# A decoder block's mixer: terms ordered by distance, and a grouped sum replaced by three additions of halves

**Profiler page.** One profiled execution on the slowest core, in us unless ns is written; L12 is line 12 of the kernel. 1 busy time (PEld: TensorE's weight loads), 2 busy tenths in 40 slices (PEclk: granted clock), 3 DMA queues, 4 the chain that ended last, 5 costly groups with the idle time before them and its releaser, 6 DMA issues.

```text
span 1012.2 us, 16736 instructions
## 1 busy us (share of the span) xinstructions
PE 886.8 (88%) x5125; PEld 683.9 (68%) x5126; DVE 617.1 (61%) x1845; ACT 325.0 (32%) x912; POOL 306.3 (30%) x346
## 2 busy tenths in 40 slices
PE   3989998999999987699998895957999999999991
PEld 3877777777777865466655563647787878787870
DVE  6676877687785866399999999965222222222220
ACT  3463645454454554011111221310222222222220
POOL 4100100000100000466666652213345444544421
PEclk9998999899898986799999997975999999999996
DMA  9000000000000060255665652988266676534326
GB/s 343 7 2 1 2 1 3 0 0 0 0 2 1 2 250 1 99 201 200 243 216 212 212 202 118 321 304 337 52 165 183 162 218 173 118 72 74 62 41 186
DMA packets 34194, 121.14 MB, mean 120 GB/s; under 512 B 4256, under 2 KB 4256, under 8 KB 33440
## 3 DMA queue, kind: packets, MB, share of 16 engines
q1 hardware_dynamic: 25408, 100.07, 27.2%
q0 software_dynamic: 8736, 20.45, 10.5%
HBM read 78.75 MB, written 45.96 MB: 123 GB/s over the span
## 4 chain that ended last, share of the span: by engine, by line
PE 56%; DVE 30%; issue 8%; ACT 2%; POOL 1%; DMA 1%; DVEq 1%; POOLq 0%; ACTq 0%
PE ps L1178 15%; PE ps L1441 15%; PE ps L1461 10%; DVE QX L977 7%; DVE terms L967 5%; DVE terms L969 5%; PE ps L1235 4%; PE ps L1248 3%; PE ps L1434 2%; DVE terms L971 2%; DVE sc L855 2%; PE ps L1188 1%; PE ps L1452 1%; PE ps L1262 1%; ACT sc L658 1%
## 5 line engine op out<-in xcount | busy, mean ns | idle before, releaser
L1340 PE MATMUL ps<-kv,strip 128*128 128x320 f32 x640 | 180.8, 439 | 15.7 <-DVE terms L971 15.0
L1441 PE MATMUL ps<-whl,xgTh 128*128 x624 | 169.6, 354 | 3.2 <-DVE xgTl L1131 1.6
L1340 PEld LDWEIGHTS ps<-kv,strip 128*128 128x128 f32 x640 | 120.4, 192 | 76.1 <-issue 24.8
L1441 PEld LDWEIGHTS ps<-whl,xgTh 128*128 128x128 f32 x624 | 109.0, 191 | 21.6 <-issue 21.6
L658 ACT ACTIVATE sc<-sc,nm 128x128 f32<-128x128 f32 (+1 forms) x256 | 112.8, 445 | 22.5 <-DVE nm L843 22.2
L1461 PE MATMUL ps<-wd,guT 128*128 (+1 forms) x234 | 107.1, 593 | 0.8 <-DVE guT L1140 0.8
L1441 PE MATMUL ps<-whl,xgTl 128*128 x312 | 101.3, 325 | 0.0
L1138 DVE COPY guT<-ps 128x256 f32<-128x256 f32 x39 | 16.6, 425 | 135.7 <-PE ps L1452 135.7
L465 POOL TENSOR_TENSOR rs<-ve,mhalf 128x2 f32<-128x2 f32 x16 | 11.4, 712 | 267.1 <-DVE ve L806 267.1
L1235 PE MATMUL ps<-kT,qT 32*128 32x128 f32 (+1 forms) x512 | 70.6, 366 | 15.5 <-DVE mx L839 15.5
L524 POOL TENSOR_TENSOR kv<-cx 128x1280 f32 (+1 forms) x32 | 74.3, 2333 | 23.2 <-PE ps L1340 22.7
(11 more groups left out here) (172 smaller groups left out, 1657.4 us busy)
## 6 DMA issues: line engine op xcount, KB each, us to landing
whl<-split_weights SPq DMA_DIRECT2D x32, 704.0 KB, 5.8
split_weights<-xhi SPq DMA_DIRECT2D x16, 704.0 KB, 3.2
split_weights<-xlo SPq DMA_DIRECT2D x16, 704.0 KB, 5.2
strip<-kern_rows SPq DMA_DIRECT2D x32, 256.0 KB, 4.6
cx<-ctx_rev SPq DMA_DIRECT2D x1, 6144.0 KB, 18.1
wd<-w_down SPq DMA_DIRECT2D x8, 768.0 KB, 11.2
xraw<-w_up SPq DMA_DIRECT2D x8, 704.0 KB, 4.2
xraw<-w_gate SPq DMA_DIRECT2D x8, 704.0 KB, 4.1
```

Of the source, the lines that this page charges most:

```text
L1340: mm = pe.matmul(convolved(r)[:, B * lo:B * lo + B, 0:PAIRS], strip[:, r, P * (lo - m):P * (lo - m) + P], kv[:, r, B * m:B * m + B, :], st ...
L1441: mm = pe.matmul(ps[:, bank_w, 0:F], rows[:, r % 2, c, :], whl[:, bass.ds(e, 1), m, part, F * c:F * c + F].squeeze(1), start=(c == 0 and i ...
```

**Timings so far.**

| what | value |
|---|---|
| time, three runs | 1013.92 us median (1012.62 to 1014.06) |
| the profiled execution's own time; its span | 1013.98 us; 1012.2 us |
| busy share of the span: PE, VectorE (DVE), ScalarE (ACT), GpSimd (POOL) | 88%, 61%, 32%, 30% |
| mixer loop on VectorE: first product starts, last sum ends | 429.85 us, 627.07 us |
| a head: that stretch by 32 | 6.16 us |
| window 480 to 520 us, busy: PE, DVE, POOL | 36.12, 37.90, 25.85 us |
| granted PE clock in that window | 1.00 |
| GpSimd: kv product of a head; xlo of every second head | 2.33 us; 3.18 us |
| start of DVE's products and sum in one head | 472.96, 474.40, 475.76; 476.57 us |

**Reference program.**

```python
x = x + attention(layernorm(x))
x = x + mixer(ctx, ctx, layernorm(x), ssm_kernel, D, 8)
x = x + experts(layernorm(x))

def mixer(k, v, q, ssm_kernel, D, head_dim):        # 32 heads of 8 channels, 8 batches, L = 512
    kv = einsum('bhil,bhjl->bijhl', k_, v_)         # k and v are the same ctx here
    y = causal convolution of kv along L with ssm_kernel[h]
    out = y + kv * D[h]
    out = einsum('bijhl,bhil->bjhl', out, q_)
```

**Patch.** The 40 products of a head are laid out distance first, channel second, on GpSimd's side, in PSUM and in the terms. The terms' rows are eight wide and eleven (`SPOT`) apart; the eight rows are summed by adding the lower four rows to the upper four, then two to two, then one to one, each an ordinary addition of two SBUF operands. The grouped sum (`tensor_reduce` over the innermost axis) goes.

```diff
-SPILL = MIRROR * MD
-TERMS = (MD + MIRROR) * MD
+SPOT = MD + MIRROR
+TERMS = MD * SPOT
...
-                pool.tensor_tensor(kv[:, r, :, :].rearrange("p n (i d) -> p n i d", d=DIAGS),
-                                   c[:, :, 0:MD].unsqueeze(3).to_broadcast([P, EC * B, MD, DIAGS]),
-                                   windows(c, [[MW * MH, EC * B], [1, MD], [1, DIAGS]]),
+                pool.tensor_tensor(kv[:, r, :, :].rearrange("p n (d i) -> p n d i", d=DIAGS),
+                                   c[:, :, 0:MD].unsqueeze(2).to_broadcast([P, EC * B, DIAGS, MD]),
+                                   windows(c, [[MW * MH, EC * B], [1, DIAGS], [1, MD]]),
                                    ALU.mult).then_inc(kv_ready, 1)
...
-                dve.tensor_tensor(spots(0, [[MD, MD], [1, DIAGS]]), y,
-                                  windows(q, [[MW, EC * B], [1, MD], [1, DIAGS]]), ALU.mult)
-                dve.tensor_tensor(spots(MD + DIAGS, [[MD, MD], [MD + 1, MIRROR]]), y[:, :, :, 1:1 + MIRROR],
-                                  q[:, :, 0:MD].unsqueeze(3).to_broadcast([P, EC * B, MD, MIRROR]), ALU.mult)
-                dve.tensor_tensor(spots(DIAGS - 2 * MD, [[MD, MIRROR], [MD + 1, MIRROR]]),
-                                  y[:, :, MD - MIRROR:MD, 1:1 + MIRROR],
-                                  q[:, :, MD - MIRROR:MD].unsqueeze(3).to_broadcast([P, EC * B, MIRROR, MIRROR]),
+                dve.tensor_tensor(spots(0, 0, [[SPOT, DIAGS], [1, MD]]), y,
+                                  windows(q, [[MW, EC * B], [1, DIAGS], [1, MD]]), ALU.mult)
+                dve.tensor_tensor(spots(DIAGS, 1, [[SPOT + 1, MIRROR], [1, MD]]), y[:, :, 1:1 + MIRROR, :],
+                                  q[:, :, 0:MD].unsqueeze(2).to_broadcast([P, EC * B, MIRROR, MD]), ALU.mult)
+                dve.tensor_tensor(spots(DIAGS, 1 - MIRROR, [[SPOT + 1, MIRROR], [1, MIRROR]]),
+                                  y[:, :, 1:1 + MIRROR, MD - MIRROR:MD],
+                                  q[:, :, MD - MIRROR:MD].unsqueeze(2).to_broadcast([P, EC * B, MIRROR, MIRROR]),
                                   ALU.mult).then_inc(y_read, 1)
                 dve.wait_ge(y_read, h + 1)
                 carry()
-                dve.tensor_reduce(mixer_rows(h), spots(0, [[MD, MD], [1, MD]]), AX.X, ALU.add).then_inc(mixed, 1)
+                half = MD // 2
+                dve.tensor_tensor(spots(0, 0, [[SPOT, half], [1, MD]]), spots(0, 0, [[SPOT, half], [1, MD]]),
+                                  spots(half, 0, [[SPOT, half], [1, MD]]), ALU.add).then_inc(halved, 1)
+                dve.wait_ge(halved, 2 * h + 1)
+                carry()
+                half = MD // 4
+                dve.tensor_tensor(spots(0, 0, [[SPOT, half], [1, MD]]), spots(0, 0, [[SPOT, half], [1, MD]]),
+                                  spots(half, 0, [[SPOT, half], [1, MD]]), ALU.add).then_inc(halved, 1)
+                dve.wait_ge(halved, 2 * h + 2)
+                carry()
+                dve.tensor_tensor(mixer_rows(h), spots(0, 0, [[1, MD]]), spots(1, 0, [[1, MD]]),
+                                  ALU.add).then_inc(mixed, 1)
```

More of the change, by code:

```diff
@@ L121, in decoder_block @@
         qe = at("qe", [P, 2, EC * B, MW], 64)
-        terms_at = at("terms", [P, SPILL + EC * B * TERMS], 148)
+        terms_at = at("terms", [P, EC * B * TERMS], 148)
         kern_sb = at("kern_sb", [MH, KPAD], 180)
@@ L250, in decoder_block @@
         y_full, y_read, mixed = sem("y_full"), sem("y_read"), sem("mixed")
+        halved = sem("halved")
         x2T_full, x2_ready = sem("x2T_full"), sem("x2_ready")
@@ L955, in contract, with spots @@
             def contract(h, r):
-                y = convolved(r)[:, :, 0:PAIRS].rearrange("p n (i d) -> p n i d", d=DIAGS)
+                y = convolved(r)[:, :, 0:PAIRS].rearrange("p n (d i) -> p n d i", d=DIAGS)
                 q = qe[:, r % 2, :, :]
                 z = terms_at[:, :]
-                def spots(start, dims):
-                    return windows(z, [[TERMS, EC * B]] + dims, SPILL + start)
+                def spots(row, at, shape):
+                    return windows(z, [[TERMS, EC * B]] + shape, row * SPOT + at)
                 dve.wait_ge(qe_ready, h + 1)
                 dve.wait_ge(y_full, h + 1)
-                dve.tensor_tensor(spots(0, [[MD, MD], [1, DIAGS]]), y,
-                                  windows(q, [[MW, EC * B], [1, MD], [1, DIAGS]]), ALU.mult)
-                dve.tensor_tensor(spots(MD + DIAGS, [[MD, MD], [MD + 1, MIRROR]]), y[:, :, :, 1:1 + MIRROR],
-                                  q[:, :, 0:MD].unsqueeze(3).to_broadcast([P, EC * B, MD, MIRROR]), ALU.mult)
-                dve.tensor_tensor(spots(DIAGS - 2 * MD, [[MD, MIRROR], [MD + 1, MIRROR]]),
-                                  y[:, :, MD - MIRROR:MD, 1:1 + MIRROR],
-                                  q[:, :, MD - MIRROR:MD].unsqueeze(3).to_broadcast([P, EC * B, MIRROR, MIRROR]),
+                dve.tensor_tensor(spots(0, 0, [[SPOT, DIAGS], [1, MD]]), y,
[5 more added lines that the diff above has]
+                                  q[:, :, MD - MIRROR:MD].unsqueeze(2).to_broadcast([P, EC * B, MIRROR, MIRROR]),
                                   ALU.mult).then_inc(y_read, 1)
```

**After the run.** Change in run time: +5.3%.

The changed kernel takes 1067.65 us (median of 4 runs, 1067.03 to 1070.15) against 1013.99 us of the kernel before in the same comparison: ratio 1.0533, 95% interval 1.0509 to 1.0557, so it is slower by 5.3%.

The account below looks back on a forecast made before the run. VectorE set the 6.16 us head, with PE bounding little below; GpSimd holding the additions, 1.2 us net over 32 heads, against 6 us gained, made about 31 us slower: 1045 us, range 1006 to 1085.

Parts of the forecast that it names:

- The additions' own cost: Mixer loop, VectorE: sums of 1024, 512 and 256 elements cost 1.22, 0.69, 0.42 us; with gaps 0.37 us more a head.
- They would be held by GpSimd: Mixer loop: VectorE's additions read two SBUF operands and would be held beside GpSimd's work, at least 0.9 us a head.
- The row it was read from: Just before the loop: a 0.54 us VectorE instruction took 3.93 us beside three GpSimd products; additions expected held likewise.
- 1.2 net: Mixer loop: expected blocking of VectorE's additions by GpSimd, 1.2 us a head over 32 heads.
- the 6 us gained: Mixer loop, VectorE: cheaper mirror product less the additions' extra cost, 0.2 us a head, 6 us in all.
- The floor of 0.9: Mixer loop: GpSimd busy 3.9 us a head, only the three products' 3.0 us hide it; at least 0.9 must block.
- The second product: Mixer loop, VectorE: mirror product of 768 elements falls from 1.54 to 0.95 us with runs of eight, 0.57 less.
- The third product: Mixer loop, VectorE: product of 288 elements keeps its runs of three and its 0.67 us.
- The bound by TensorE: Mixer loop: PE work of 5.62 us a head bounds at little below today's pace of 6.16 us.
- 1006 or 1008 us as the best case: Whole kernel: additions block little or not and the product of 288 gains: 1006 us, 1008 with PE as bound.

**Why the prediction was right in its direction and its range.**

The time forecast was 1045 us, slower by 31, with a range of 1006 to 1085; it came out at 1067.65, slower by 54. The main cause is that VectorE's three additions, each with both operands in SBUF, are held while GpSimd runs an instruction that reads SBUF: 73.6 us of the loop's 251.2. It is shown from both sides. With GpSimd's two instructions replaced by memsets of the same tiles none of the 96 additions was held and the kernel took 990.2 us; with the third addition alone made a sum with one operand stream, that one never took more than 0.69 us beside GpSimd, where it had had a median of 2.30, and the kernel took 1047.9 us.

Point by point:

- **The additions' own cost.** Forecast 1.22, 0.69 and 0.42 us by the rate of an older addition of SBUF operands; the shortest of each measured 1.22, 0.69 and 0.43. Right.
- **They would be held by GpSimd.** Right: 32 of the 96 additions were. The Trainium skill (SBUF — State Buffer, "Who interferes with whom") says that a VectorE instruction with two SBUF inputs contends with a GpSimd instruction that reads SBUF and not with one that only writes it, as the second input comes through a shared read interface. For these instructions the runs agree in all three points: held beside GpSimd's kv product (2.3 us) and its low parts of the weights, xlo (3.2 us), not held beside memsets, not held with one SBUF operand.
- **The row it was read from.** The prediction expected the additions to be held in the way of a 0.54 us VectorE instruction that took 3.93 us "while GpSimd made three products". That was misread twice. The 3.93 us belong to the pair at 9.29 us, beside a GpSimd select of 3.88 us; the pair beside the products took 4.99 us, 2.5 each. And this instruction reads one SBUF tensor, so it doesn't bear on two operands. In the kernel whose GpSimd only writes, where no addition was held, the same pair was still held beside memsets, 3.83 us for the two. Which property of it decides is not shown here. The first three lines are of the kernel before, the other two of the kernel with memsets:

```profile
9.29 4.38 DVE L811 TENSOR_SCALAR hn<-X,mv,rs 128x512 f32<-128x512 f32 x2
9.51 3.88 POOL L492 TENSOR_SCALAR_AFFINE_SELECT bias_tab<-bias_tab 128x4096 f32<-128x4096 f32 x1 [0.89 <-DVE bias_tab L883]
...
414.68 4.99 DVE L811 TENSOR_SCALAR hn<-X,mv,rs 128x512 f32<-128x512 f32 x2 [0.80 <-POOL rs L465]
```

```profile
411.33 3.65 POOL L525 MEMSET kv<- 128x1280 f32 x3
411.42 3.83 DVE L809 TENSOR_SCALAR hn<-X,mv,rs 128x512 f32<-128x512 f32 x2 [0.80 <-POOL rs L466]
```

- **How much.** This term was mis-sized: "1.2 net" a head, 38 us, from which the 6 us gained were to be taken; the holds came to 73.6 us, 2.3 a head. The step that failed is how much of GpSimd's 3.9 us a head the three products would hide. The floor of 0.9 assumed that they hide their full 3.0. Added up over the trace of the changed kernel, GpSimd's kv products and xlo fill 121.6 us of the loop, 3.8 a head, and of these only 28.4 us, 0.9 a head, lie between the start of a head's first product and the start of its first addition. GpSimd's work doesn't fall under the products. Its xlo waits for ScalarE, whose own work starts when the third product ends, so it comes 2.0 to 2.1 us behind that product, just ahead of the third addition, which it held in nine heads. A kv product is released by the end of a convolution, or follows an xlo. In seven heads a kv product held the first addition, so that the second met the xlo and the third the next kv product; such a head took 11.6 us, where one that meets nothing takes 5.5.
- **The second product.** Forecast 0.95 for 1.54 us; measured 0.947. Right in size, wrong in reason. I put it down to "runs of eight in place of three"; the cause is that the old layout wrote with a stride of 9 elements. With only the stride of the two mirror products made 1 in the old kernel, runs of three and all, it took 0.94 us.
- **The third product.** Said to keep 0.67 us with its runs of three; it fell to 0.45, for the same reason. With that a head that meets nothing takes 5.49 us, not the 5.96 I had. So what the change gives back on VectorE was under-sized: VectorE's heads started 6.08 to 6.14 us apart before, loop returns aside, and now 5.49, so 32 times about 0.61, some 19.5 us instead of 6.
- **The bound by TensorE.** "PE bounds at little below today's pace", read from bursts of 5.62 us, and 1006 or 1008 us as the best case: wrong. A burst that ends in a gap counts its last matmul in full (0.43 us), while matmuls without a gap between them start 0.27 us apart; so twenty of them, a head, cost 5.42 us. Nor does 1006 follow from the prediction's own terms: 6 us gained and 32 times 0.22 for the product of 288 make about 1001, and a pace of 5.62 us about 997. The old kernel with its mirror products written at stride 1 took 988.6 us, the changed kernel with memsets in GpSimd's place 990.2.

The two errors of size lie on opposite sides: 19.5 us gained instead of 6, 73.6 us held instead of 38. Their difference is 54 us, and 54.0 us is what the loop grew by. The time forecast, 31 us over, came of two wrong sizes.

**What to carry to other kernels.**

A sum of halves by ordinary additions costs about the same as a grouped sum where nothing runs beside it (1.22, 0.69 and 0.43 us against 2.29), but it changes what the instruction reads: two SBUF operands in place of one. Where GpSimd reads SBUF beside it, price each such instruction with the chance of a full GpSimd instruction (here 2.3 to 3.2 us, for an addition of 0.43), and the more such instructions there are, the more of them can meet one. Before changing a layout, look for a stride in the output or the input of the slow instruction and try that alone: here the stride was what made the mirror products slow. The kernel that showed it took 988.6 us but puts terms in wrong places, so it shows the cause and isn't a kernel to use.

**What the runs showed of the hardware that was not expected.**

Three of VectorE's fp32 instructions were slowed by a stride of their innermost dimension in SBUF. Writing with a stride of 9 elements: 768 elements in 1.54 us against 0.94 at stride 1, and 288 in 0.67 against 0.44, with the same operands. Reading with a stride of 11, eight elements at a time: 2048 elements in 3.72 us against 2.29. With about 0.15 us of fixed time that is 1.8 and 1.7 ns an element in place of 1.04. The Trainium skill (SBUF — State Buffer, "Door 1: The DMA port swizzle") says that SBUF has lines of 16 bytes and that each access to a new line pays a penalty. Strides of 36 and 44 bytes go to a new line with each element, and these three times agree. A fourth doesn't: the sum over two rows 11 elements apart, which also goes to another line with each element, read its 512 elements in 0.69 us, 1.04 ns each, with no penalty. So the innermost stride alone doesn't set the price, and the measurement stands over the rule. What the sum over eight such rows has and the sum over two hasn't is not shown here, nor where between 4 and 36 bytes the slowing begins.

A hold goes both ways: in the kernel with memsets a GpSimd addition of a single element, 0.194 us by its median, took 0.96 us where it began inside an addition of VectorE. VectorE lost 73.6 us to GpSimd in the changed kernel and GpSimd about 5.7 to VectorE.
